# Feed-forward up products as three f16 products, with their weights split by GpSimd inside the attention turns

**Profiler page.** The page is one execution under the profiler, slowest core; times in us unless marked ns, Lnnn a source line. Parts: engine busy times, 40 slices in busy tenths (PEclk is TensorE's granted clock), DMA queues, the critical chain, the costliest instruction groups (busy, mean ns, idle before and its releaser), DMA issues.

```text
span 519.6 us, 15301 instructions
## 1 busy us (share of the span) xinstructions
PE 494.7 (95%) x5685; PEld 388.8 (75%) x5686; DVE 403.5 (78%) x742; ACT 384.3 (74%) x732; POOL 303.2 (58%) x276
## 2 busy tenths in 40 slices
PE   5797999999999999999999999999999999989997
PEld 5355668876887688768886888688867888856796
DVE  5796788778877887788778877888788758768774
ACT  3696877987788778877887789778877899427411
POOL 5596756885688468956785679557955780000000
PEclk9999999999999999999999999999999999999999
DMA  8947972324131413151324132313332230000000
GB/s 214 215 110 175 293 176 52 74 63 101 40 85 48 116 34 87 47 120 26 81 62 105 26 81 76 91 33 74 91 76 48 62 74 1 3 0 2 1 1 20
DMA packets 25289, 40.09 MB, mean 77 GB/s; under 512 B 4624, under 2 KB 9488, under 8 KB 25232
## 3 DMA queue, kind: packets, MB, share of 16 engines
q1 hardware_dynamic: 25232, 39.25, 31.1%
HBM read 13.79 MB, written 0.26 MB: 27 GB/s over the span
## 4 chain that ended last, share of the span: by engine, by line
PE 77%; DVE 12%; DMA 3%; ACT 3%; issue 3%; SPq 1%; POOL 0%; another core or an unknown queue 0%; DVEq 0%; ACTq 0%
PE bank L1152 12%; PE bank L1158 11%; PE bank L1233 10%; PE bank L1249 9%; PE bank L1192 9%; PE bank L1234 9%; PE bank L1259 5%; DVE max_part L790 4%; PE bank L1466 3%; DMA w_sb<-in_ctx_tail 3%; DVE v L830 2%; DVE kv_hi L739 1%; PE bank L1474 1%; PE bank L1411 1%; PE bank L1131 1%
## 5 line engine op out<-in xcount | busy, mean ns | idle before, releaser
L513 POOL TENSOR_TENSOR probs_lo<-probs,probs_hi 128x512 f16<-128x512 f32 x229 | 265.7, 1173 | 115.2 <-ACT probs_hi L572 110.5
L567 ACT ACTIVATE probs<-bank 128x512 f32<-128x512 f32 x256 | 155.0, 606 | 52.1 <-PE bank L1234 41.1
L790 DVE TENSOR_REDUCE max_part<-bank 128x1 f32<-128x512 f32 x256 | 165.8, 684 | 19.3 <-PE bank L1192 19.3
L572 ACT ACTIVATE probs_hi<-bank 128x512 f16<-128x512 f32 x248 | 149.8, 604 | 0.0
L1233 PE MATMUL bank<-q_both,k_st 128*128 128x256 f16 x512 | 125.8, 273 | 5.1 <-DVE q_both L850 3.2
L1234 PE MATMUL bank<-q_both,k_st 128*128 128x256 f16 x512 | 125.6, 273 | 0.0
L1249 PE MATMUL bank<-v,probs_hi 128*128 128x129 f16 x1024 | 99.3, 220 | 0.4 <-ACT probs_hi L572 0.3
L1192 PE MATMUL bank<-k_hi,q_pad 128*128 128x512 f16 x256 | 96.2, 379 | 1.7 <-ACT k_hi L596 1.4
L1249 PEld LDWEIGHTS bank<-v,probs_hi 128*128 128x128 f16 x1024 | 76.8, 98 | 22.8 <-ACT probs_hi L572 0.5
L1259 PE MATMUL bank<-v,probs_lo 128*128 128x65 f16 x1024 | 71.0, 193 | 0.0
L1234 PEld LDWEIGHTS bank<-q_both,k_st 128*128 128x128 f16 x512 | 50.0, 98 | 16.2
(11 more groups left out here) (187 smaller groups left out, 768.1 us busy)
## 6 DMA issues: line engine op xcount, KB each, us to landing
k_st<-k_hi SPq DMA_DIRECT2D x128, 128.0 KB, 2.3
k_st<-k_lo SPq DMA_DIRECT2D x64, 128.0 KB, 2.3
kv_raw<-in_w_kv SPq DMA_DIRECT2D x9, 256.0 KB, 2.9
w_sb<-in_w SPq DMA_DIRECT2D x1, 1280.0 KB, 13.1
q_raw<-in_w_q SPq DMA_DIRECT2D x9, 128.0 KB, 3.5
probs<-in_ctx_main SPq DMA_DIRECT2D x2, 512.0 KB, 6.5
probs<-in_ctx_tail SPq DMA_DIRECT2D x4, 256.0 KB, 8.5
w_sb<-in_ctx_main SPq DMA_DIRECT2D x2, 512.0 KB, 11.8
```

What stands on the lines that cost most here:

```text
L513: pool.tensor_tensor(probs_lo[:, t % PROBS, :], probs[:, t % PROBS, :], probs_hi[:, t % PROBS, :], ALU.subtract).then_inc(lo_ready, 2 if w ...
L567: act.activation(probs[:, t % PROBS, :], score_b[t % 2][:, :], ACT.Exp).then_inc(probs_ready, 1)
L572: act.activation(probs_hi[:, t % PROBS, :], score_b[t % 2][:, :], ACT.Exp).then_inc(hi_ready, 1)
L790: dve.tensor_reduce(max_part[:, j % 4, j // 4:j // 4 + 1], banks[j % len(banks)][:, :], AX_X, ALU.max).then_inc(max_taken, 1)
```

**Starting point.**

| | before |
|---|---|
| time, median of 3 runs (lowest, highest) | 520.56 us (519.62, 521.21) |
| the profiled execution's own time | 522.26 us |
| its span | 519.6 us |
| TensorE (PE) busy | 494.7 us, 95% |
| VectorE (DVE) busy | 403.5 us, 78% |
| ScalarE (ACT) busy | 384.3 us, 74% |
| GpSimd (POOL) busy | 303.2 us, 58% |
| TensorE in the chain that ended last | 77% |

**Reference program.**

```python
x = x + cross_attention(layernorm(x), ctx)      # 16 heads of 64, 256 queries, 4096 context rows
x = x + self_attention(layernorm(x))            # 16 heads of 16, causal, one shared key and value head
x = x + ffn(layernorm(x))

def expert(xf, w1, w3, w2):                     # D = 256, H = 128
    return silu(xf @ w1) * (xf @ w3) @ w2
# 8 routed experts weighted by the softmax of their two best logits (top 2), plus 2 shared ones;
# all ten are computed for all 256 tokens, everything in f32
```

**Modification.** The f32 weights of the up products are no longer loaded whole. In each of the seven turns up to three blocks (128 x 256, one of w1 or w3 of one expert) are loaded into a staging buffer, and GpSimd scales each by 256, rounds it to f16 and takes the remainder, one of these three operations behind each of steps 18 to 26. GpSimd also splits each transposed input tile into f16 halves before its first up product. Each f32 product becomes three f16 products, and the silu and the gate product take the scale out again. The loops of the DMA queue and of GpSimd over the turns are written out.

```diff
--- before.py
+++ after.py
@@ -72,6 +72,8 @@
 TE = NQ * EA
 
 HEAD = 8
+W_STEPS = (18, 19, 20, 21, 22, 23, 24, 25, 26)
+W_TURN = len(W_STEPS) // 3
 Q_STEP = 8
 K_STEP = 9
 MAX_STEP = 11
@@ -186,8 +188,11 @@
         first_gate = sb("first_gate", [P, NQ, E], F32)
         second_gate = sb("second_gate", [P, NQ, E], F32)
         gates = sb("gates", [P, NQ, E], F32)
-        w1_sb = sb("w1_sb", [P, EA, DC, H], F32)
-        w3_sb = sb("w3_sb", [P, EA, DC, H], F32)
+        w13_raw = sb("w13_raw", [P, W_TURN, DC * H], F32)
+        w13_hi = sb("w13_hi", [P, EA, 2, DC * H], F16)
+        w13_lo = sb("w13_lo", [P, EA, 2, DC * H], F16)
+        xt_hi = ctx_lo[:, 0:NQ * DC * P].rearrange("p (h n) -> p h n", h=NQ)
+        xt_lo = ctx_lo[:, NQ * DC * P:2 * NQ * DC * P].rearrange("p (h n) -> p h n", h=NQ)
         w2_sb = sb("w2_sb", [P, EA, D], F32)
         act_h = sb("act_h", [P, 2, P], F32)
         minus_half = sb("minus_half", [P, 1], F32)
@@ -201,6 +206,7 @@
 
         x_loaded, bo_loaded, w_tail_loaded = sem("x_loaded"), sem("bo_loaded"), sem("w_tail_loaded")
         w2_loaded = sem("w2_loaded")
+        w13_loaded, w13_split, x_split = sem("w13_loaded"), sem("w13_split"), sem("x_split")
         ctx_loaded = [sem(f"ctx_loaded{i}") for i in range(RESTACKS)]
         kv_loaded, q_loaded, o_loaded = sem("kv_loaded"), sem("q_loaded"), sem("o_loaded")
         restacked = [sem(f"restacked{i}") for i in range(RESTACKS)]
@@ -257,7 +263,7 @@
             if j < 2:
                 flat, at = probs[:, :, :].rearrange("p b n -> p (b n)"), j * 2 * RESTACK
             else:
-                flat, at = (w1_sb, w3_sb)[j - 2][:, :, :, :].rearrange("p e c h -> p (e c h)"), 0
+                flat, at = (w13_hi, w13_lo)[j - 2][:, :, :, :].rearrange("p e k n -> p (e k n)").bitcast(F32), 0
             return flat[:, at:at + RESTACK], flat[:, at + RESTACK:at + 2 * RESTACK]
 
         def wait_ctx_split(engine, j):
@@ -267,6 +273,10 @@
             engine.wait_ge(ctx_lo_ready, j + 2)
             if j > 0:
                 engine.wait_ge(ctx_pool_lo, j)
+
+        def turn_blocks(p):
+
+            return range(W_TURN * p, min(W_TURN * (p + 1), 2 * EA))
 
         def max_banks(former):
 
@@ -390,33 +400,25 @@
                 (w_proj_sb[:, :, :], w_proj.rearrange("(c p) n -> p c n", p=P)),
                 (router_w_sb[:, :, :], router_w.rearrange("(c p) n -> p c n", p=P)),
                 (router_b_sb[:, :], router_b.rearrange("(a d) -> a d", a=1).broadcast_to([P, E])),
-                (w1_sb[:, :, :, :], w1.rearrange("e (c p) h -> p e c h", p=P)),
-                (w3_sb[:, :, :, :], w3.rearrange("e (c p) h -> p e c h", p=P)),
             ):
                 sp_q.dma_start(to, frm).then_inc(w_tail_loaded, 16)
             sp_q.dma_start(w2_sb[:, :, :], w2.rearrange("e h d -> h e d")).then_inc(w2_loaded, 16)
 
-            with sp_q.Fori(0, PAIRS - 1) as i:
-
-                def now(value):
-                    return sp_q.snap(sp_q.to_reg(value))
-
-                after_next = now(i + 2)
-                split = now(i * 2 + 4)
-                parts = [now((i + 1) * CHUNKS + 2 * (g + 1)) for g in range(RESTACKS)]
-                former = [now(i * TILES + 8 * (g + 1)) for g in range(RESTACKS)]
-                w_o_i = w_o[bass.ds(i, 1), :, :].rearrange("a p d -> (a p) d")
-                w_kv_i = w_kv[bass.ds(after_next, 1), :, :].rearrange("a p d -> (a p) d")
-                w_q_i = w_q[bass.ds(after_next, 1), :, :, :].rearrange("a p c d -> (a p) c d")
-                sp_q.wait_ge(x_added, i + 1)
-                sp_q.dma_start(o_raw[:, :], w_o_i).then_inc(o_loaded, 16)
-                sp_q.wait_ge(wk_split, split)
-                sp_q.wait_ge(wv_split, split)
-                sp_q.dma_start(kv_raw[:, :], w_kv_i).then_inc(kv_loaded, 16)
-                sp_q.wait_ge(q_ready, after_next)
-                sp_q.dma_start(q_raw[:, :, :], w_q_i).then_inc(q_loaded, 16)
+            for p in range(PAIRS - 1):
+                sp_q.wait_ge(x_added, p + 1)
+                sp_q.dma_start(o_raw[:, :], w_o[p]).then_inc(o_loaded, 16)
+                sp_q.wait_ge(wk_split, 2 * p + 4)
+                sp_q.wait_ge(wv_split, 2 * p + 4)
+                sp_q.dma_start(kv_raw[:, :], w_kv[p + 2]).then_inc(kv_loaded, 16)
+                sp_q.wait_ge(q_ready, p + 2)
+                sp_q.dma_start(q_raw[:, :, :], w_q[p + 2]).then_inc(q_loaded, 16)
+                if p > 0:
+                    sp_q.wait_ge(w13_split, 3 * W_TURN * p)
+                for b in turn_blocks(p):
+                    sp_q.dma_start(w13_raw[:, b % W_TURN, :].rearrange("p (c h) -> p c h", h=H),
+                                   (w1, w3)[b % 2][b // 2].rearrange("(c p) h -> p c h", p=P)).then_inc(w13_loaded, 16)
                 for g in range(RESTACKS):
-                    restack(g, parts[g], former[g])
+                    restack(g, (p + 1) * CHUNKS + 2 * (g + 1), p * TILES + 8 * (g + 1))
             sp_q.wait_ge(wo_ready, PAIRS - 1)
             sp_q.dma_start(o_raw[:, :], w_o[PAIRS - 1]).then_inc(o_loaded, 16)
             sp_q.wait_ge(kv_loaded, 16 * (PAIRS + 1))
@@ -521,11 +523,30 @@
                     for h in range(NQ):
                         ins = pool.tensor_tensor(xs[:, h, :], x_in[:, h, :], bo_all[:, :], ALU.add)
                     ins.then_inc(x_added, 1)
-            with pool.Fori(0, PAIRS - 1) as i:
+            wait_ctx_split(pool, RESTACKS - 1)
+
+            def split_up(p, k):
+                b, part = W_TURN * p + k // 3, k % 3
+                if b not in turn_blocks(p):
+                    return
+                raw, hi = w13_raw[:, b % W_TURN, :], w13_hi[:, b // 2, b % 2, :]
+                if part == 0:
+                    pool.wait_ge(w13_loaded, 16 * (turn_blocks(p)[-1] + 1))
+                    pool.tensor_scalar(raw, raw, W_SCALE, None, ALU.mult).then_inc(w13_split, 1)
+                elif part == 1:
+                    pool.wait_ge(w13_split, 3 * b + 1)
+                    pool.tensor_copy(hi, raw).then_inc(w13_split, 1)
+                else:
+                    pool.wait_ge(w13_split, 3 * b + 2)
+                    pool.tensor_tensor(w13_lo[:, b // 2, b % 2, :], raw, hi, ALU.subtract).then_inc(w13_split, 1)
+
+            for p in range(PAIRS - 1):
                 for t in range(HEAD, TILES):
-                    step(i, t)
+                    step(p, t)
+                    if t in W_STEPS:
+                        split_up(p, W_STEPS.index(t))
                 for t in range(HEAD):
-                    step(i + 1, t)
+                    step(p + 1, t)
             def inverse_std(h, count):
 
                 pool.wait_ge(var_tile_ready, count)
@@ -536,6 +557,13 @@
                 inverse_std(h, h + 1)
             for h in range(NQ):
                 inverse_std(h, NQ + h + 1)
+
+                pool.wait_ge(xt3_ready, h + 1)
+                xt_tile = xt[:, :, h * P:(h + 1) * P]
+                hi, lo = (part[:, h, :].rearrange("p (c n) -> p c n", c=DC) for part in (xt_hi, xt_lo))
+                pool.tensor_copy(hi, xt_tile).then_inc(x_split, 1)
+                pool.wait_ge(x_split, 2 * h + 1)
+                pool.tensor_tensor(lo, xt_tile, hi, ALU.subtract).then_inc(x_split, 1)
 
                 pool.wait_ge(gap_ready, h + 1)
                 pool.tensor_tensor(e_gap[:, h:h + 1], base_e[:, :], gap[:, h:h + 1], ALU.pow).then_inc(gap_exp, 1)
@@ -712,7 +740,8 @@
                 act.wait_ge(h_ready, s + 1)
                 if s >= 2:
                     act.wait_ge(gated_ready, s - 1)
-                act.activation(act_h[:, s % 2, :], bank[s % 3][:, 0:P], ACT.Silu).then_inc(silu_ready, 1)
+                act.activation(act_h[:, s % 2, :], bank[s % 3][:, 0:P], ACT.Silu,
+                               scale=1.0 / W_SCALE).then_inc(silu_ready, 1)
 
 
         @block.vector
@@ -1053,7 +1082,8 @@
                     take_tile(xt, 0, bank[5], xt3_psum, 1, xt3_ready)
             def gate_up(s):
                 dve.wait_ge(silu_ready, s + 1)
-                dve.tensor_tensor(gated(s), bank[s % 3][:, P:2 * P], act_h[:, s % 2, :], ALU.mult).then_inc(gated_ready, 1)
+                dve.scalar_tensor_tensor(gated(s), bank[s % 3][:, P:2 * P], 1.0 / W_SCALE, act_h[:, s % 2, :],
+                                         ALU.mult, ALU.mult).then_inc(gated_ready, 1)
 
             def add_expert(s):
                 h, e = s // EA, s % EA
@@ -1381,7 +1411,7 @@
                 tile_transposes(bank[h], xn, h, xn_ready, 3 + h, xt_psum)
             keep_warm(10, max_b[1])
             pe.wait_ge(xt_ready, 3)
-            pe.wait_ge(w_tail_loaded, 16 * 8)
+            pe.wait_ge(w_tail_loaded, 16 * 6)
             pe.wait_ge(consts, ALL_CONSTS)
             for c in range(DC):
                 ins = pe.matmul(max_b[0][:, 0:N], w_sk_sb[:, c, :], xt[:, c, :], start=(c == 0), stop=(c == DC - 1))
@@ -1459,12 +1489,16 @@
                     pe.wait_ge(s_exp, FILLS - 2 + s)
                 else:
```

(14 more changed lines are left out.)

**Effect.** Run time went down by 1.0%.

The kernel after takes 516.97 us in the median (514.78 to 517.41; one run of 629.49 us, in which TensorE was granted 0.75 of its clock on the mean, is left out of the range and of the ratio; the median counts it, and would be 516.59 us without it), beside 521.26 us for the kernel before, the median of six runs. The ratio is 0.9899, 95% interval 0.9873 to 0.9924: 4.0 to 6.6 us faster. The time lies 0.2 us from the predicted one. Where the gain comes from is another matter.

The account below looks back on a forecast made before the run. The prediction took TensorE to bound the last 27 us, the feed-forward passes, and expected nothing from the turns or loads: 520.6 - 4.1 for the ups + 0.3 for a wait = 516.8 us, range 514.6 to 519.8 us.

Parts of the forecast that it names:

- a gain that was put too high: Up products of the feed-forward part: 4.1 us saved, less a 0.3 us wait of TensorE; 3.8 us in all.
- the kernel before, put at 520.6 us in the sum: Whole kernel before the change: 520.6 us, the starting time from which the forecast terms were counted.
- Twelve f16 products are then 0.65 us, and an up saves 0.24 us.: TensorE, feed-forward end: an up of eight f32 instructions takes 0.89 us; as twelve f16 products 0.65 us.
- Seventeen ups lie in the TensorE stretch: 4.1 us.: From about 493 to 515 us the chain is TensorE alone; seventeen shorter ups there save 4.1 us.
- The down product was taken as unchanged.: TensorE passes, feed-forward end: a down product was put at 0.43 us, with no change to it forecast.
- I take these as even: Ups of experts 0 and 1: 0.5 us gained, against part of up to 1.2 us for GpSimd's two input operations.
- TensorE should wait a little for the second tile's normalisation, 0.3 us.: Feed-forward part: with shorter passes TensorE waits for the second tile's normalisation, adding 0.3 us.
- At most 0.6 us each: GpSimd in the turns: 60 added operations of 128x256, at most 0.6 us each, 35 us in all.
- I expect nothing from the turns.: Seven turns: TensorE busy throughout the chosen steps, GpSimd's added work fits, so no gain or loss there.
- The room in the steps: Chosen steps: GpSimd busy 1.7 to 2.3 of 2.75 us; a 1.9 us step with 1.2 us work fits another 0.6.
- The rival: GpSimd late from steps 18 to 26, each of seven turns 1 us longer, about 524 us; slower outcome given 0.12.

**Why the prediction was right in the time, and where it was wrong.**

The main cause of the measured outcome is in two parts, and only the smaller was foreseen. The f16 up products with the split of the input shorten the feed-forward part by 2.3 us: alone they gave a ratio of 0.9956. The larger part, 2.9 us, comes from where the last of GpSimd's new operations stands in a turn: one idle operation at that place, and nothing else of the change, gave a ratio of 0.9961 and shortened the six turns from 317.5 to 314.7 us. In the profiled run of the kernel after 1.7 us were lost from about 46 to 95 us of the span, where TensorE's clock fell to 0.50. That the predicted 516.8 us met 516.97 us is luck: a gain that was put too high (3.8 us for 2.3) stood beside one that was not seen (2.9 us), and the kernel before, put at 520.6 us in the sum, took 521.26 us. Less the two gains that would be 516.1 us, so a loss of about 1 us was not seen either.

An up is here the pair of up products of one expert and one tile, a down its down product, and a pass one of each.

- *"Twelve f16 products are then 0.65 us, and an up saves 0.24 us."* Right: 0.67 us in place of 0.89, 0.22 saved.
- *"Seventeen ups lie in the TensorE stretch: 4.1 us."* This is the step that failed. In the chain before (the chain of work that ended last), two of the seventeen had already run while VectorE made the gates, and fifteen followed from 493.98 us on. Only the last twelve, behind the second tile's transposes, still lie one behind the other in the chain: from those transposes (498.38 us before, 496.40 after) to the end of the last up it was 16.6 us and is 14.7 us, so 1.9 us in twelve passes, 0.16 a pass. The three ahead of them gave 0.2 us together: in the chain after, VectorE's sum and normalisation of the second tile (493.98 to 496.36 us) stand in the place of the last two.
- *The down product was taken as unchanged.* In the last twelve passes it went from 0.43 to 0.49 us between f16 products, another term that was left out: 12 x 0.06 = 0.7 us.
- *"I take these as even"*, of the first two ups against the split of the first input tile. Right to 0.13 us: GpSimd's two operations took 0.41 and 0.68 us, up(0) began 0.3 us later behind the first tile's sum than before, and from that sum to the reciprocal that VectorE makes behind the second up it was 8.35 us and is 8.22 us.
- *"TensorE should wait a little for the second tile's normalisation, 0.3 us."* The wait came: three ups should have given 0.7 us at 0.22 each, and the stretch from the first down product behind the gates to the transposes became only 0.2 us shorter (5.07 to 4.87). So about 0.5 us went to the wait, with the second tile's projection on TensorE, which is 0.22 us longer in the chain (0.87 to 1.09).
- *"At most 0.6 us each"*, of GpSimd's 60 operations in the turns. The multiplication took 0.85 us, the copy 0.40, the remainder 0.67; 38 us in all against the 35 said. It made no difference: with the same operations two steps earlier the six turns took 317.4 us, what they took before the change.
- *"I expect nothing from the turns."* The room in the steps was read rightly, but the interplay with VectorE was not looked at. In the profile before, the rounding of the next key weights (f32 to f16, 128x256, all in SBUF) took 1.25 us behind step 26 of six turns, while the same operation on the value weights, some 12 us later, took 0.29 us. In the sixth turn it had begun 0.06 us behind the start of a GpSimd operation of 1.17 us and ended 0.15 us behind its end. The next VectorE operation took 1.26 us beside the next one of GpSimd, where its shortest time is 0.41 us. Behind the two on VectorE's queue stood what the next turn's first scores wait for. One 0.7 us operation of GpSimd at the right place turned two whole waits (2.6 us from the start of the operation ahead of the two, `neg_max`) into a part and a whole (2.1 us).
- *The rival*, GpSimd late in the short steps and 1 us more in each turn, didn't occur.

The Trainium skill, "SBUF — State Buffer", section "Who interferes with whom", says that VectorE in a two-port mode and GpSimd hold the port pair that they share for a whole instruction, and that the other one is blocked until it ends. The traces agree in the main: a rounding of 0.28 us took 1.25 us beside a GpSimd operation of 1.17 us, and a conversion of 0.42 us took 4.11 us beside a memset of 4.36 us. The same section has `tensor_scalar` among the operations that can enter such a mode; here even one of 128x4 elements took 0.62 to 0.68 us in place of 0.17 us.

Why the clock fell near 45 us stays open. It is no mark of the kernel after alone. Of the seven profiled kernels of this case, the kernel before and the one with only its loops written out kept the full clock there, and from the first step to VectorE's first negated maxima behind it (`neg_max`) they took 47.1 and 47.2 us. In the five others, the one with a single idle operation among them, the clock fell to between 0.50 and 0.61 over 4 us, and the stage took 47.7 to 48.8 us. A span of 513.1 us at a mean clock of 1.00 shows that the kernel after can also run without the loss. TensorE waits for VectorE ahead of that place in all of them, and had worked for 1.4 of 4 us where the clock stayed and for 1.5 of 4 us in the kernel after, where it fell. So I take it as variation from run to run, which is argued and not shown.

**What to carry to other kernels.**

When work is put on GpSimd, look not only for free time there but at the VectorE operations that read and write SBUF beside it. If one of them takes several times its shortest duration, and something on the critical path stands behind it on its queue, the place of GpSimd's operations can be worth more than their number: here one idle operation gave as much as the f16 products (ratios of 0.9961 and 0.9956). And before a saving per pass is multiplied by the passes, check for each stretch that the chain stays on the same engine when the passes are shorter. A time that comes out as predicted says nothing on the reasons; the differences between fixed points of two traces do.

**What the runs showed of the hardware.**

- VectorE's f32 to f16 conversion within SBUF, 128x256, takes 0.28 us by itself and up to 1.26 us when a GpSimd operation of 1.17 us has just begun; one of 128x512 took 4.11 us in place of 0.42 beside a GpSimd memset of 4.36 us. A VectorE operation with two inputs in SBUF (`kv_lo`, 128x256) took 0.41 us at its shortest and 1.26 us beside a GpSimd operation. VectorE operations of the same stretches that read PSUM (`v<-bank,v`, 128x512) kept their 0.68 us.
- GpSimd was slower beside them too: its remainder that began with VectorE's `kv_hi` took 1.28 us (357.74 to 359.02 in the kernel after), where the median of the 229 is 1.16 us.
- After 3.63 us in which TensorE stood idle for a VectorE conversion, its granted clock was 0.50 from 434 to 440 us of the span and 0.96 from 440 to 445 us.
- GpSimd on 128x256 elements from SBUF: multiplication in f32 0.85 us, copy to f16 0.40 us, subtraction to f16 0.67 us.
- An f32 down product (two instructions of 256 columns) advances the chain by 0.43 us between f32 products and by 0.49 us between f16 products.
